# A decoder layer's expert phase: the gate exponential moved from ScalarE to GpSimd

**Profiler page.** One profiled execution on the slowest core, in us unless ns is written; L12 is line 12 of the kernel. 1 busy time (PEld: TensorE's weight loads), 2 busy tenths in 40 slices (PEclk: granted clock), 3 DMA queues, 4 the chain that ended last, 5 costly groups with the idle time before them and its releaser, 6 DMA issues. The chain is left out here.

```text
span 1201.2 us, 18323 instructions
## 1 busy us (share of the span) xinstructions
PE 1073.5 (89%) x6617; PEld 621.0 (52%) x6617; DVE 782.7 (65%) x1754; ACT 681.6 (57%) x826; POOL 260.4 (22%) x297
## 2 busy tenths in 40 slices
PE   5889999999999999874699999797499999999997
PEld 4554443443444444353499999696243444444443
DVE  5659898888888888439566656464637355465343
ACT  4641367667766676643333333222377878878884
POOL 0001010011111112244500000122624424343443
PEclk9976699999999999976699999897599999999998
DMA  3000000000000000041100000002455466556442
GB/s 107 1 10 1 1 1 1 2 1 2 2 2 1 2 3 2 2 138 58 46 0 0 0 0 0 11 1 65 107 115 132 116 133 146 124 115 156 108 106 70
DMA packets 24618, 56.70 MB, mean 47 GB/s; under 512 B 4990, under 2 KB 15870, under 8 KB 20350
## 3 DMA queue, kind: packets, MB, share of 16 engines
q1 hardware_dynamic: 24544, 55.74, 19.2%
HBM read 46.02 MB, written 3.15 MB: 41 GB/s over the span
## 5 line engine op out<-in xcount | busy, mean ns | idle before, releaser
L713 ACT ACTIVATE att_prob<-att_banks 128x1024 f32<-128x1024 f32 (+3 forms) x320 | 270.5, 897 | 164.2 <-PE att_banks L671 163.1
L1562 ACT ACTIVATE ffn_hid<-ffn_banks 128x1024 f32<-128x1024 f32 x256 | 244.3, 1027 | 75.1 <-PE ffn_banks L1515 75.1
L735 DVE TENSOR_REDUCE att_pmax<-att_banks 128x1 f32<-128x512 f32 x384 | 242.5, 684 | 26.9 <-PE att_banks L649 25.9
L649 PE MATMUL att_banks<-keep_kst,keep_qst 62*128 62x512 f32 (+3 forms) x640 | 218.4, 481 | 11.6 <-DVE att_pmax L739 3.8
L649 PEld LDWEIGHTS att_banks<-keep_kst,keep_qst 62*128 62x128 f32 x640 | 101.9, 197 | 178.8 <-DVE att_pmax L735 106.6
L1660 DVE SCALAR_TENSOR_TENSOR keep_v<-ffn_banks,keep_b,keep_attn 128x512 f32<-128x512 f32 x128 | 95.9, 750 | 125.0 <-PE ffn_banks L1523 110.6
L1515 PE MATMUL ffn_banks<-ffn_stack,keep_w 98*128 98x512 f32 x512 | 158.1, 428 | 21.5 <-issue 10.9
L1480 POOL TENSOR_TENSOR keep_v<-keep_v 128x512 f32<-128x512 f32 x96 | 129.1, 1345 | 195.4 <-DVE keep_v L1660 191.7
L685 PE MATMUL att_banks<-att_prob,keep_vh 128*32 128x512 f32 (+3 forms) x1280 | 153.0, 553 | 0.0
L671 PE MATMUL att_banks<-keep_qst,keep_kst 64*128 64x512 f32 (+3 forms) x640 | 148.0, 405 | 5.5 <-ACT att_prob L713 5.4
L640 POOL TENSOR_SCALAR_AFFINE_SELECT att_prob<-att_prob 128x256 f32<-128x256 f32 x128 | 51.5, 408 | 456.8 <-ACT att_prob L713 455.4
(11 more groups left out here) (226 smaller groups left out, 1535.3 us busy)
## 6 DMA issues: line engine op xcount, KB each, us to landing
keep_attn<-scratch_gates SPq DMA_DIRECT2D x128, 256.0 KB, 4.7
ffn_stack<-ffn_th SPq DMA_DIRECT2D x32, 128.0 KB, 4.8
keep_attn<-in_x SPq DMA_DIRECT2D x4, 512.0 KB, 8.1
keep_x<-in_x SPq DMA_DIRECT2D x4, 512.0 KB, 7.0
ffn_stack<-ffn_tl SPq DMA_DIRECT2D x16, 128.0 KB, 5.8
out<-keep_x SPq DMA_DIRECT2D x4, 512.0 KB, 6.2
keep_wf<-in_ctx SPq DMA_DIRECT2D x1, 1664.0 KB, 8.3
keep_wf<-in_ctxT SPq DMA_DIRECT2D x1, 1602.0 KB, 9.3
```

The costliest lines, as they stand in the source:

```text
L649: return pe.matmul(banks[:, bank, 0:width], qst[rows, at(query(g, h, qb * P), P)], kst[rows, at(key(g, h, c * CH), width)], start=True, st ...
L713: act.activation(prob[:, k % plan.SLOTS, heads, off:CH], banks[:, 2 * pair:2 * pair + 2, off:CH], ACT.Exp, scale=SCALE).then_inc(exp_done, 1)
L735: return dve.tensor_reduce(out, banks[:, bank, 0:width], AX.X, ALU.max)
L1562: act.activation(hid[:, first:first + len(own), :], banks[:, A + UB * (j % AS):A + UB * (j % AS) + len(own), :], ACT.Gelu).then_inc(gelu_d ...
```

**Old kernel.**

| | before |
|---|---|
| median of 3 runs | 1199.37 us |
| profiled execution, its own time | 1203.14 us |
| its span in the profile | 1201.2 us |
| TensorE (PE) busy | 1073.5 us, 89% |
| VectorE (DVE) busy | 782.7 us, 65% |
| ScalarE (ACT) busy | 681.6 us, 57% |
| GpSimd (POOL) busy | 260.4 us, 22% |
| GELU, `ffn_hid` L1562 | 256 of 1027 ns |
| VectorE's weighing, `keep_v` L1660 | 128 of 750 ns |
| GpSimd's add, `keep_v` L1480 | 96 of 1345 ns |
| the exponential, `ffn_expd` L1575 | 4 of 632 ns |
| GpSimd's second weight subtraction of chunk 0, L1470 | at 849.82 us, for 1.59 us |

**Computes.**

```python
h = x @ Wm + bm
t = h.reshape(bs * L_ * H, HD)                      # 2048 * 8 rows of 32
logits = t @ expert_emb                             # 16 experts
w = jax.nn.softmax(logits, axis=-1)
topw, topi = jax.lax.top_k(w, K)                    # K = 2
hmid = jax.nn.gelu(jnp.einsum('td,edi->tei', t, W1) + b1, approximate=False)
eo = jnp.einsum('tei,eio->teo', hmid, W2) + b2
sel = jnp.take_along_axis(eo, topi[:, :, None], axis=1)
comb = (sel * topw[:, :, None]).sum(axis=1)
out = comb.reshape(bs, L_, d) @ Wo + bo
```

**Patch.** GpSimd computes the exponential of the shifted logits as the number e, kept in a column of one element for each partition, to the power of the difference. It does so for chunk 0 behind its two weight subtractions, and for chunk c+1 ahead of its add for half 10 of chunk c. ScalarE's exponential and the item "expd" are gone; ScalarE's two weight casts, which stood behind the exponential of chunk 0, stand at the item "gate" of chunk 0.

```diff
...
     def route(c):
 
         return {(0, 1): [("prod", c * KD)], (0, 3): [("high", c * KD)], (1, 1): [("prod", c * KD + 1)], (1, 3): [("high", c * KD + 1)],
-                (3, 1): [("gate", c)], (4, 1): [("expd", c)], (9, 1): [("turn", c)]}
-
-    order += [("prod", 0), ("high", 0), ("prod", 1), ("high", 1), ("gate", 0), ("expd", 0)]
+                (3, 1): [("gate", c)], (9, 1): [("turn", c)]}
+
+    order += [("prod", 0), ("high", 0), ("prod", 1), ("high", 1), ("gate", 0)]
     order += [("chain", (0, s)) for s in range(CHAIN)]
     for j in range(blocks + lag):
         if j < blocks:
...
 
 
 CHAIN = 14
+EULER = 2.718281828459045
 
 
 def phase_experts(nc, io, keep):
...
         hid = ph.sb("hid", [P, HU, CH])
         stack = ph.sb("stack", [W1ROWS, 2 * KD, 4, CH], F32R)
         th, tl = ph.sb("th", [P, KD, CH], F32R), ph.sb("tl", [P, KD, CH], F32R)
+        euler = ph.sb("euler", [P, 1])
         gsb, bias = ph.sb("gsb", [P, CH]), ph.sb("bias", [P, D])
         row = {n: ph.sb(n, [P, G, NE]) for n in ("shifted", "expd", "eq", "cand", "first", "rest", "second", "chosen", "wgt")}
         col = {n: ph.sb(n, [P, G]) for n in ("max", "sum", "rsum", "top", "pick")}
...
         wof = staged[:, NE * EI:NE * EI + KD * D].rearrange("p (k d) -> p k d", k=KD)
         banks = ph.ps("banks", [P, 8, CH])
         A, RING = 0, (6, 7)
-        a_ready, gelu_done, ring_ready, ring_read, added, comb_high, stored, ones_set, ffn_in, ffn_split, x_added, th_done, expd_done, \
+        a_ready, gelu_done, ring_ready, ring_read, added, comb_high, stored, ones_set, ffn_in, ffn_split, x_added, th_done, expd_done, euler_set, \
             chain_s, weighed, gates_out = map(ph.sem, (
                 "a_ready", "gelu_done", "ring_ready", "ring_read", "added", "comb_high", "stored", "ones_set", "ffn_in", "ffn_split", "x_added",
-                "th_done", "expd_done", "chain", "weighed", "gates_out"))
+                "th_done", "expd_done", "euler_set", "chain", "weighed", "gates_out"))
         wide_in = [ph.sem(f"wide_in{s}") for s in range(WS // WB)]
         stacked = [ph.sem(f"stacked{s}") for s in range(2)]
         STACKED = 12 * 16
         order = expert_order(NBLK, NHALF, LAG)
-        ring = {item: n for n, item in enumerate(i for i in order if i[0] not in ("first", "high", "expd", "chain"))}
+        ring = {item: n for n, item in enumerate(i for i in order if i[0] not in ("first", "high", "chain"))}
 
         def units(j):
             return range(UB * j, min(UB * (j + 1), NU))
...
 
         @block.gpsimd
         def _(pool):
+            def exponent(c):
+                pool.wait_ge(ring_read, ring["gate", c] + 1)
+                pool.tensor_tensor(row["expd"][:, :, :], euler[:, 0:1].unsqueeze(2).broadcast_to([P, G, NE]),
+                                   row["shifted"][:, :, :], ALU.pow).then_inc(expd_done, 1)
+
             pool.memset(stack[96:W1ROWS, :, :, :].rearrange("p r h t -> p (r h t)").bitcast(F32), 1.0).then_inc(ones_set, 1)
             flat = "p e i -> p (e i)"
             pool.wait_ge(ones_set, 1)
+            pool.memset(euler[:, :], EULER).then_inc(euler_set, 1)
+            pool.wait_ge(euler_set, 1)
             pool.wait_ge(ffn_split, 2)
             pool.tensor_tensor(w1[64:97, :, :].rearrange(flat), w1f[64:97, :], w1[64:97, :, :].rearrange(flat),
                                ALU.subtract).then_inc(ffn_split, 1)
             pool.wait_ge(ffn_split, 3)
             pool.tensor_tensor(wol[:, :, :], wof, woh[:, :, :], ALU.subtract).then_inc(ffn_split, 1)
+            exponent(0)
             for b in range(NB):
                 pool.tensor_tensor(x2[:, b, :], x2[:, b, :], bias[:, :], ALU.add).then_inc(x_added, 1)
             for i in range(NHALF):
                 rq, r, q, g, h = place(i)
+                if i % HPC == 10 and i // HPC + 1 < NC:
+                    exponent(i // HPC + 1)
                 if g == 0:
                     continue
                 pool.wait_ge(ring_read, ring["second", i] + 1)
...
             for kind, what in order:
                 if kind == "first":
                     first(what)
-                if kind in ("first", "high", "expd", "chain"):
+                if kind in ("first", "high", "chain"):
                     continue
                 n = ring[kind, what]
                 if n >= 2:
...
                     act.wait_ge(stacked[(c - 1) % 2], STACKED * ((c - 1) // 2 + 1))
                 act.activation(th[:, k, :], banks[:, RING[ring["prod", n] % 2], :], ACT.Identity, bias=bcol[:, k:k + 1]).then_inc(th_done, 1)
 
-            def exponent(c):
-                act.wait_ge(ring_read, ring["gate", c] + 1)
-                act.activation(row["expd"][:, :, :], row["shifted"][:, :, :], ACT.Exp).then_inc(expd_done, 1)
-
             behind = 2
             for kind, what in order:
                 if kind == "first" and what >= behind:
                     gelu(what - behind)
                 if kind == "high":
                     high_part(what)
-                if kind == "expd":
-                    exponent(what)
-                    if what == 0:
-                        act.wait_ge(ffn_in, 96)
-                        act.activation(w1[:, :, :].rearrange("p e i -> p (e i)"), w1f, ACT.Copy).then_inc(ffn_split, 1)
-                        act.activation(woh[:, :, :], wof, ACT.Copy).then_inc(ffn_split, 1)
+                if (kind, what) == ("gate", 0):
+                    act.wait_ge(ffn_in, 96)
+                    act.activation(w1[:, :, :].rearrange("p e i -> p (e i)"), w1f, ACT.Copy).then_inc(ffn_split, 1)
+                    act.activation(woh[:, :, :], wof, ACT.Copy).then_inc(ffn_split, 1)
             for j in range(NBLK - behind, NBLK):
                 gelu(j)
 
...
             for kind, what in order:
                 if kind == "chain":
                     choose(*what)
-                if kind in ("first", "high", "expd", "chain"):
+                if kind in ("first", "high", "chain"):
                     continue
                 n = ring[kind, what]
                 dve.wait_ge(ring_ready, n + 1)
```

**Outcome.** Change in run time: +23.3%.

The kernel took 1480.48 us, the median of 4 runs (1479.76 to 1483.58), against 1199.61 us before (median of four runs, one more than in the table above): the ratio is 1.2328, with a 95% interval from 1.2304 to 1.2352. That is 281 us slower, far outside the range that was given.

A forecast was written before the change was run, and what follows sets the result against it. TensorE was taken as the bound under the experts, in fixed order with ScalarE and VectorE. 1199.4 - 6 (table loads) + 8 (chunk 0) + 27 (later chunks) = 1228, said as 1230 us; range 1192 to 1320 us, slower 0.82.

The forecast's parts named there:

- The price of the power: GpSimd, one 128x512 power per chunk: priced by no row, an add's 1345 ns as floor; the sum used 12 us.
- Its other prices: Alternative costs of one power: 20 us gives about 1260 us, 35 us about 1320 us, under 3 us about 1193 us.
- How the later chunks are stopped: Three later chunks: the power holds VectorE's two-input steps, bank reading stops, then TensorE stops 9 us each, 27 us.
- the adds' wait: GpSimd's own adds in the later chunks wait too, inside the same time as VectorE's hold, with no extra cost.
- The slack: Later chunks: TensorE runs on for about 3 us after VectorE stops reading banks, then stops.
- Chunk 0: Start of experts: power behind GpSimd's two subtractions delays the sum; TensorE waits at the weights' transpose, about 8 us.
- an earlier start of the casts and subtractions: Chunk 0: without the exponential, casts and subtractions start perhaps 2 us earlier, taken off the power's delay.
- The gain: Three later chunks: removing ScalarE's table loads and exponential gives back about 2 us a chunk, 6 us in all.

**Why the prediction was wrong.**

The direction was right, slower, but the forecast was 1230 us with a range from 1192 to 1320 us, and the kernel took 1480.5 us. The main cause of the outcome is the price of the power on GpSimd: 82.0 us for each of four instructions of 128x512, 328 us in all, where an add of that shape takes 1.3 us. With a subtraction in its place, and everything else of the change kept, the kernel took 1192.2 us, 0.9932 of the kernel before.

- **The price of the power, the step that failed.** The prediction's sum took one power as 12 us, about nine adds. No row and no run carries that figure; the runs show 82.0 us, about 60 adds. Its other prices went up to 35 us. The rows gave a floor and no ceiling, and the range treated the guess as if it had been bounded. The prediction's sum with 82 us instead of 12 gives 1199.4 - 6 + (82 - 4.4) + 3 x (82 - 3) = 1508 us, where 1480.5 us were measured: this one term is more than the whole miss of 250 us, and the 27.5 us too much come almost all from the slack below (3 x 9.6 = 28.8 us).
- **How the later chunks are stopped, wrong in mechanism.** The prediction had VectorE's two-input steps held by the power, as they are by GpSimd's subtraction. They are not: in the middle of the power they took 0.69 us, as when alone, while under the 4.49 us subtraction such a step took 3.88 us; only one that began 0.6 us into a power took 1.41 us. What stops VectorE is that GpSimd's own adds stand behind the power and the four product buffers fill. A run with ScalarE's exponential kept, and the powers written into a tile that nobody reads, took 1476.0 us: nearly the same loss with no result to wait for. The prediction had put the adds' wait "inside the same time", as a side effect. The exponentials themselves are read two steps behind the blocked weighing, so by the order of VectorE's steps they would have stopped it about 1.4 us later had the adds not; that is worked out, not run.
- **The slack, 3 us forecast, 12.6 us measured.** TensorE runs 14.8 us into the power and resumes 2.2 us after it; the first of the three stops is 69.3 us, the other two 68.8 us. With the power for half of the elements (41.2 us, and a subtraction of 0.7 us for the rest) the first stop was 29.2 us, the same slack within 0.1 us, and the kernel took 1322.9 us. Had a power cost the 12 us assumed, the later chunks would by this hardly have been stopped; that is worked out, not run.
- **Chunk 0, right in mechanism.** TensorE waits for the weights at their transpose, 83.1 us instead of 3.6 us, and the first weighing comes 75.2 us later in the phase. The prediction took off 2.4 us, because the sum reads the exponentials that much after GpSimd is free, and 2 us for an earlier start of the casts and subtractions: 82 - 4.4 = 77.6 us. The power in fact started 4.8 us earlier, 13.8 us after ScalarE's first pass (843.20 - 829.39), where GpSimd was free 18.7 us after it before (851.41 - 832.75); 82.4 us of power less 2.4 and 4.8 us is the measured 75.2 us. With ScalarE's exponential kept and the powers unread the kernel stopped in chunk 0 all the same, for the adds: VectorE waited 65.8 us.
- **The gain, right and a little small.** The forecast was 6 us for the table loads that vanish from the three later chunks; with a subtraction in the power's place the stretch behind the first weighing was 8.0 us shorter. Seven of eight loads of 1283 ns are gone. The Trainium skill, "ScalarE activation tables: per-element evaluation and per-set limits", section "What a function is on this engine", gives 1283 ns between two functions of different sets; this trace agrees. The earlier start of the casts is worth little by itself: with a subtraction in the power's place the first weighing came only 1.6 us earlier in the phase, because the choice on VectorE, 16.4 us long there and 17.2 us before, ends last.
- **Where that gain went in the changed kernel.** The stops sum to 208.5 us, and the stretch behind the first weighing grew by 205.2 us, so 3.3 us of the 8.0 us is left. Behind each stop TensorE runs at first at the lower of its two clock levels (1.2 instead of 2.4 GHz). At the first stop the granted share is 1.00 before it, 0.51 in the idle stretch and 0.53 in the 4.3 us behind it, and the next two groups of 8 matmuls took 1.93 and 1.82 us, against 1.06 us before. That is 1.6 us; at the other two stops the same two groups took 1.7 and 1.3 us more, about 4.7 us in all.

**What to carry to other kernels.**

An operation that no row of the trace prices is to be priced alone before it is moved; an add of the same shape was off by a factor of 60 here, and one instruction run by itself would have told. When work goes to a little used engine (GpSimd was busy 22% of the time), the question is not its free share but how long its other customers can wait: here 12.6 to 13.2 us, and nearly everything beyond it was paid in full. The trace puts that slack down to the four product buffers and two banks; their number was not varied. Spreading the same powers thinner was not tried, but it can't win: 328 us of powers and 127 us of adds are more than the 371 us that the experts take.

**What the runs showed of the hardware.**

- A power on GpSimd takes 0.16 us a column of float32 (81.94 us for 512 columns, 41.2 for 256, 20.72 for 128), the same for the two sets of values, the two forms of the base and the two numbers of partitions (16 and 128) that were run. A multiplication of the same operands took 1.04 us.
- A long GpSimd instruction with two SBUF inputs does not as such hold VectorE. The Trainium skill, "GPSIMD Engine Reference", section "Key points", says that the two engines share SBUF interfaces and that VectorE instructions with two SBUF inputs contend. The trace agrees for the subtraction (3.88 us for a step of 0.69 us). Under the power it shows the contention only at the start: a step that began 0.6 us into it took 1.41 us, and those in its middle took 0.69 us each.
